# Single-row fetches of a graph kernel, issued in every second step instead of in every step

## What was changed

In each group of eight steps SyncE issues 16, 16, 12 and 16 rows in the first, third, fifth and seventh, and none in the others; ScalarE issues 16, 16, 20 and 16 in the second, fourth, sixth and eighth. Each engine's total stays 60 and 68. A step without rows does nothing for them. ScalarE loads the offsets into up to 16 registers ahead of their DMAs, where it had loaded up to 8; SyncE has loaded all of a step's offsets at once before and after, and now has 12 or 16 to load. The first group of a layer has its own steps, adapted to the new counts.

```diff
--- before.py
+++ after.py
@@ -49,10 +49,11 @@
 FAR_AT = BODY - 1
 FAR_LOAD, FAR_SCALE = -6, -4
 ROW_BYTES = 4 * FEAT
-FAR_SP = (8, 4, 8, 8, 8, 8, 8, 8)
-FAR_ACT = (8, 8, 8, 8, 8, 8, 8, 12)
-FAR_BY_SP = (-1, (0, 0, 1, 2, 3, 4, 5, 6))
-FAR_BY_ACT = (-3, (1, 1, 2, 2, 3, 3, 3, 4))
+LOADED = 16
+FAR_SP = (16, 0, 16, 0, 12, 0, 16, 0)
+FAR_ACT = (0, 16, 0, 16, 0, 20, 0, 16)
+FAR_BY_SP = (-1, (0, 0, 1, 1, 3, 3, 5, 5))
+FAR_BY_ACT = (-3, (1, 1, 2, 2, 3, 3, 4, 4))
 WARM = 2
 
 
@@ -343,6 +344,8 @@
 
             first_at, steps_of_first = plan
             for e, n in enumerate(table):
+                if not n:
+                    continue
                 tile = far_tiles(c, k, first_at + e)
                 if tile is not None and not (isinstance(c, int) and tile[0] == 0):
                     yield tile[0], tile[1], sum(table[:e]), n
@@ -801,8 +804,8 @@
                             act.wait_ge(prod_done, C)
                     act.wait_ge(far_scaled, at + BODY * (l * n_far + 1))
                     act.sem_inc(turn["act"])
-                    for p in range(first, first + n, 8):
-                        few = min(8, first + n - p)
+                    for p in range(first, first + n, LOADED):
+                        few = min(LOADED, first + n - p)
                         offsets = far_offsets(mybir.EngineType.Activation, b, sum(FAR_SP) + p, few)
                         for e, v in enumerate(offsets, sum(FAR_SP) + p):
                             act.dma_start(*far_row(l, e, b, v)).then_inc(far_by_act[l][b], 16)
```

## The program it belongs to

```python
h  = act(edge_attr @ Wfc1)                 # silu in layer 0, relu in layer 1
w  = h @ Wfc2                              # 192 weights for each edge
e0, e1 = f0[edge_src], f1[edge_src]        # gather of a node's row, 160 floats
mid0 = w0 * e0 * sh0;  mid1 = w3 * sum_m(e1 * sh1)
mid2 = w1 * e0 * sh1;  mid3 = w2 * e1 * sh0
n    = segment_sum(mid, edge_dst)          # back to the nodes
x    = layernorm(x + self(x) + conv(n))
```

## Baseline

| | |
|---|---|
| time, median of three runs | 4005.53 us (4004.38 to 4009.62) |
| profiled execution, time and span | 4015.52 us, 4013.6 us |
| TensorE matmul, busy | 3637.1 us (91%) |
| VectorE, busy | 3234.6 us (81%) |
| GpSimd, busy | 2991.5 us (75%) |
| GpSimd gathers, L632 | 3124, 2960.4 us, mean 948 ns |
| ScalarE, busy | 688.1 us (17%) |
| rows fetched by ScalarE, by SyncE | 6800, 6000 |
| granted TensorE clock, mean | 0.942 |

### One profiled run, no edit

The page is one execution under the profiler, slowest core; times in us unless marked ns, Lnnn a source line. Parts: engine busy times, 40 slices in busy tenths (PEclk is TensorE's granted clock), DMA queues, the critical chain, the costliest instruction groups (busy, mean ns, idle before and its releaser), DMA issues.

```text
span 4013.6 us, 116781 instructions
## 1 busy us (share of the span) xinstructions
PE 3637.1 (91%) x24044; PEld 2994.5 (75%) x24044; DVE 3234.6 (81%) x10932; ACT 688.1 (17%) x1422; POOL 2991.5 (75%) x3148
## 2 busy tenths in 40 slices
PE   7999999998999999999879898999899989889988
PEld 6777777776777777777667777777787777777777
DVE  4788888888888888888867787787788788778877
ACT  1021212122121221212211111111111111111111
POOL 6777777777777777777757777777777777777776
PEclk8999999999999999999979999899899989999999
DMA  5333333333333333333323333333333333333332
GB/s 140 81 86 85 88 86 86 87 86 87 87 86 88 84 88 87 86 86 87 88 59 78 80 80 80 79 81 80 79 80 80 79 80 80 80 79 80 80 80 68
DMA packets 479178, 335.28 MB, mean 84 GB/s; under 512 B 298775, under 2 KB 422038, under 8 KB 478498
## 3 DMA queue, kind: packets, MB, share of 16 engines
q0 software_dynamic: 150480, 256.30, 26.0%
q1 hardware_dynamic: 313058, 67.44, 8.7%
q10 hardware_dynamic: 14960, 5.62, 0.7%
HBM read 312.99 MB, written 16.06 MB: 82 GB/s over the span
## 4 chain that ended last, share of the span: by engine, by line
POOL 25%; issue 24%; PE 20%; DVE 12%; DMA 8%; SPq 5%; DVEq 4%; ACTq 1%; ACT 0%; POOLq 0%
POOL rows L632 25%; DMA rows<-table,src 6%; PE bank L1356 5%; PE bank L1321 4%; PE bank L1358 4%; SPq L500 3%; PE w_pair L1339 3%; PE w_pair L1335 2%; DVE sh_vec L968 2%; DVE sh_dot L973 2%; DVEq L1048 2%; DVE hot L962 2%; DMA src<-in_src 1%; SPq L374 1%; DVE prod L1022 1%
## 5 line engine op out<-in xcount | busy, mean ns | idle before, releaser
L632 POOL DMA_INDIRECT rows<-table,src x3124 | 2960.4, 948 | 1004.2 <-issue 884.5
L1356 PE MATMUL bank<-hot,prod 128*128 128x96 f32 x6448 | 1395.0, 299 | 291.5 <-DVE acc L1042 279.6
L1356 PEld LDWEIGHTS bank<-hot,prod 128*128 128x128 f32 x6448 | 1033.0, 198 | 455.4 <-DVE acc L1042 344.1
L1358 PE MATMUL bank<-hot,prod 128*128 128x48 f32 x6448 | 1151.0, 261 | 0.0
L1358 PEld LDWEIGHTS bank<-hot,prod 128*128 128x128 f32 x6448 | 1017.4, 199 | 0.0
L706 ACT ACTIVATE hidden<-bank 128x256 f32<-128x256 f32 (+1 forms) x806 | 395.6, 491 | 2955.0 <-PE bank L1321 1203.7
L1321 PE MATMUL bank<-attr,fc1w 128*128 128x256 f32 (+1 forms) x1612 | 769.2, 561 | 14.2 <-ACT hidden L706 10.8
L968 DVE TENSOR_TENSOR sh_vec<-rows,bank 128x384 f32<-128x384 f32 x806 | 445.5, 553 | 390.1 <-DMA rows<-table,src 364.0
L1335 PEld LDWEIGHTS w_pair<-fc2w,hidden 100*128 100x128 f32 x3224 | 581.7, 200 | 226.4 <-issue 226.1
L1339 PE MATMUL w_pair<-fc2w,hidden 128*128 128x384 f32 x1612 | 622.4, 511 | 0.0
L1335 PE MATMUL w_pair<-fc2w,hidden 100*128 100x192 f32 x3224 | 620.9, 337 | 0.0
(11 more groups left out here) (122 smaller groups left out, 1736.3 us busy)
## 6 DMA issues: line engine op xcount, KB each, us to landing
rows<-table ACTq DMA_DIRECT2D x6800, 0.6 KB
rows<-table SPq DMA_DIRECT2D x6000, 0.6 KB
rows<-table,src POOLq DMA_INDIRECT x3124
attr<-in_attr SPq DMA_DIRECT2D x201, 64.0 KB
attr<-in_attr SPq DMA_DIRECT2D x201, 40.0 KB
sph<-in_sph SPq DMA_DIRECT2D x100, 64.0 KB
x_in_t<-in_xt SPq DMA_DIRECT2D x49, 96.0 KB, 2.6
x_in<-in_x SPq DMA_DIRECT2D x49, 80.0 KB, 3.4
```

What stands on the lines that cost most here:

```text
L632: return nc.gpsimd.indirect_dma_start(out=rows[:, slot, t, :], out_offset=None, in_=d[f"table{l}"][0:NT * P, :], in_offset=bass.IndirectOf ...
L1356: mm(ps[:, 0:AB_COLS], p[:, 0:C_AT], o[:, 0:SPH, :].rearrange("p b w -> p (b w)"), start=(t == 0), stop=last, skip_group_check=True)
L1358: done = mm(ps[:, AB_COLS:COUNT_COLS], p[:, C_AT:PROD], o[:, 0:SPH + 1:SPH, :], start=False, stop=last, skip_group_check=True)
```

## Timing with the edit

Change in run time: +9.2%.

The changed kernel took 4379.89 us (median of four runs, 4353.17 to 4398.12) beside 4007.57 us for the kernel before: a ratio of 1.0924, 95% interval 1.0902 to 1.0945. It is 9.2% slower, 372 us by the medians.

What follows compares the result with a forecast made beforehand. GpSimd was taken as the bound: 3124 gathers x 1.253 us = 3914 us, with node-table waits of 27.0 and 22.2 us, start and end making up the rest. The change added 0 us: 4005 us, range 3997 to 4020.

Steps and rivals of the forecast that it cites:

- 1.253: Microseconds per gather on GpSimd: 0.948 us for the gather itself plus 0.305 us of issue; 3124 of them make 3914 us.
- ring slots: Ahead of GpSimd's gathers: waiting for a free slot was claimed to cost about 2 us in all.
- the size of a burst: On ScalarE's queue: one row costs 0.40 us, so 20 rows were claimed to hold it about 8.1 us.
- the ring's lead: Products end about 9.4 us before GpSimd reuses their slot; a smaller slip was claimed not to reach it, costing 0 us.
- the light step: The step after a burst, where TensorE was claimed to make up a slip of some us.
- the rival: 20-row burst plus its step's node work uses up the lead; GpSimd loses half a microsecond per group, 4055 us; slower 0.16.
- the saved register loads: Fewer register loads between ScalarE's rows, claimed to lie off the path and so add nothing to the 0 us sum.

## Looking back

### Why the prediction was wrong

The prediction was no change, 4005 us; the kernel became 9.2% slower (4379.89 us, ratio 1.0902 to 1.0945).

**The main cause.** ScalarE issues 16 or 20 single-row DMAs between two activations, and the activation that TensorE needs next waits behind them in ScalarE's queue. Together with the node work (sums, convolution, root, copies) a group of eight steps then takes longer on ScalarE and TensorE than GpSimd needs for its gathers. With ScalarE's bursts alone, SyncE as before, the kernel took 4330 us (ratio 1.079); with SyncE's bursts alone it took 4010 us (ratio 1.0003). The timeline of ScalarE in layer 1 of the changed kernel shows a group of eight steps with node work:

```profile
2563.18 0.60 ACT L709 ACTIVATE hidden<-bank 100x512 f32<-100x512 f32 x1 [1.09 <-PE bank L1324]
2564.55 7.24 ACTq L811 DMA_DIRECT2D rows<-table  x20
2571.95 0.60 ACT L709 ACTIVATE hidden<-bank 100x512 f32<-100x512 f32 x1 [8.17 <-issue]
2573.82 0.60 ACT L709 ACTIVATE hidden<-bank 100x512 f32<-100x512 f32 x1 [1.27 <-PE bank L1324]
2574.31 0.61 ACT L721 COPY sums<-acc 128x512 f32 x1
2574.82 0.30 ACT L787 ACTIVATE far_at<-far_src 1x128 int32<-1x128 int32 x1
2575.95 5.09 ACTq L811 DMA_DIRECT2D rows<-table  x16
2581.21 0.60 ACT L709 ACTIVATE hidden<-bank 100x512 f32<-100x512 f32 x1 [6.09 <-issue]
2583.08 0.60 ACT L709 ACTIVATE hidden<-bank 100x512 f32<-100x512 f32 x1 [1.27 <-PE bank L1324]
...
2593.16 0.60 ACT L709 ACTIVATE hidden<-bank 100x512 f32<-100x512 f32 x1 [2.20 <-PE bank L1324]
...
2604.40 0.60 ACT L709 ACTIVATE hidden<-bank 100x512 f32<-100x512 f32 x1 [2.94 <-PE bank L1324]
```

The first matmul of a chunk writes to `hid_ps`, of which there is one, so the next chunk's matmul waits for the activation before it. Behind a burst come an activation, a matmul of TensorE (1.27 us of waiting), the second activation, and soon the next burst. The four pairs of steps of this group take 10.6 us (20 rows), 9.3 us (16 rows, the sums and `far_at`), 10.1 us and 11.2 us (16 rows each; in the last, TensorE also stood 2.83 us for VectorE): 41.2 us in all. GpSimd's gathers need 31 x 1.253 = 38.8 us for a group, 9.7 us for a pair. With the same bursts and no node work, a group of the same layer took ScalarE 35.9 us:

```profile
2326.14 0.60 ACT L709 ACTIVATE hidden<-bank 100x512 f32<-100x512 f32 x1 [1.19 <-PE bank L1324]
...
2362.02 0.60 ACT L709 ACTIVATE hidden<-bank 100x512 f32<-100x512 f32 x1 [1.19 <-PE bank L1324]
```

There the bursts still fit under GpSimd's 38.8 us, and no gather waited over 0.4 us from 2360 to 2660 us. Over a whole layer a group took 2190.3 / 403 x 8 = 43.5 us in layer 0, which has more node work, and 2055.9 / 403 x 8 = 40.8 us in layer 1. ScalarE and TensorE, working in turn, had become the bound in GpSimd's place: together they have 79% of the chain that ended last, GpSimd 1%.

**Right: what bounded the kernel before, and SyncE's half.** The reading that GpSimd's gathers bound it, with about 2 us lost on ring slots, holds: layer 0's 1562 gathers at 1.253 us make 1957 us, and they took 1956.3 us. SyncE's bursts alone moved nothing; only on top of ScalarE's bursts did they cost a further 50 us (4330 to 4380 us).

**Roughly right: the size of a burst.** 0.40 us for a row gave 8.1 us for 20 rows; it was 7.2 to 7.3 us, and 8.0 to 8.4 us lie between the two activations. The price of a row was not the fault.

**Wrong: that a slip below the ring's lead doesn't reach GpSimd, and that TensorE makes it up in the light step.** The loss that reaches the end was put at 0 us for this reason; it was 372 us by the medians. The products had been found to end 9.4 us before their slot was needed again. That lead was there, but it is a stock, and while node work ran the change took from it in every group: 43.5 - 38.8 = 4.7 us in layer 0 and 40.8 - 38.8 = 2.0 us in layer 1. By this estimate two groups empty it in layer 0 (9.4 / 4.7) and five in layer 1 (9.4 / 2.0). In the trace the node work begins at 187 and 2419 us and GpSimd's next long waits end at 325 and 2668 us, about three and six groups later. The light step gives back too little, as its activation can't begin before the burst ends and the next burst follows it. What should have been summed is ScalarE's time for a group of eight steps, node work included, against 38.8 us.

**Wrong: that the node work is only a remark of the rival.** In layer 0 the burst of 20 stands ahead of the copies to `x_t`, for which TensorE stood 142 us in all. With all of ScalarE's bursts a step later that wait was gone and the kernel took 4224 us (ratio 1.052). The change had made layer 0's gathers 234 us longer; the shift took 148 us of that back, and nothing in layer 1. It moved the sums, `maps` and `far_at` out of the burst steps too, so the share of `x_t` alone is not shown. The rival of the prediction had named the node work, with half a microsecond for each group; the whole loss was 372 us over 100 groups, 3.7 us each.

**Wrong: that the saved register loads lie off the path.** They lie on it once ScalarE is the bound, and saving them helps: with the same bursts but loads of up to 8 registers instead of 16 the kernel took 4562 us (ratio 1.139).

**What only looked like the cause.** GpSimd's largest added wait is for `src`, the indices of the next group, 266 us. Sending `src` two steps earlier removed that wait altogether and left 4350 us (ratio 1.086), with the wait for the products at 436 us.

**What stays open.** TensorE's clock fell too. The stretches of the changed kernel from 1014 to 1028 us (busy us of each engine, then the granted clock):

```profile
1014.00:1022.00 8.00, 4.47 (x31) 3.49 (x27) 4.01 (x14) 0.69 (x3) 5.87 (x8) 0.96 0.28 74
1022.00:1028.00 6.00, 6.00 (x26) 4.43 (x25) 3.00 (x8) 1.54 (x4) 4.66 (x5) 0.50 0.25 68
```

TensorE was busy for 4.47 of 8 us, with the standstill of 3.53 us in it, and the granted clock of the next 6 us, all busy, was 0.50, which is the level of 1.2 GHz. So this stall was paid once more when TensorE should have caught up. Its matmuls grew by 199 us in all. In the profiled executions the mean granted clock goes with the time: 0.942 before (4016 us), 0.918 with ScalarE's bursts a step later (4206 us), 0.895 with the whole change (4353 us), 0.883 with eight registers (4548 us). How much of the loss is the clock's and how much the stalls' was not tried apart.

### What to carry to other kernels

Before DMA issues are gathered into bursts on an engine that also computes, sum that queue's whole time between two of its results that others wait for, with the register loads and the other work of those steps, and set it against the step of the engine that bounds the kernel; the busy time of the page (here 16%) leaves the issue out. A lead in a ring covers a single slip, not one that comes back in every group, and what can be caught up has to be worked out as a rate. An engine that nothing waits for at once, as SyncE here, may have the bursts for nothing (ratio 1.0003), as long as what it waits for itself is on time.

### What the runs showed that was not expected

- A register load of ScalarE took 1.195 us in the median with up to 16 registers (400 of 500 loads have 16) and 0.728 us with up to 8 (800 of 900 have 8), and the first row behind a load 0.45 us where the others took 0.21 us. Fewer, larger loads were worth nearly 5 points of the ratio here (1.092 against 1.139).
- The Trainium skill, "DMA: Bandwidth & Descriptors", section "Issuing engines are not separate DMA queues", says that issuing from several engines saves only the time on the sequencer, usually small beside the DMA. Here that time is what counts: 16 rows of 0.6 KB hold ScalarE's queue for 5.28 us.
